# Attention scores on four row tiles and four PSUM banks, with the eight batches written out

### What is the reference?

```python
x = _ln(src) * (1.0 + scale) + shift
q = (x @ Wq + bq).reshape(B, S, N_HEAD, HEAD_DIM).transpose(0, 2, 1, 3)
k = (x @ Wk + bk).reshape(B, S, N_HEAD, HEAD_DIM).transpose(0, 2, 1, 3)
v = (x @ Wv + bv).reshape(B, S, N_HEAD, HEAD_DIM).transpose(0, 2, 1, 3)
scores = jnp.einsum('bhqd,bhkd->bhqk', q / math.sqrt(HEAD_DIM), k)
scores = scores + attention_bias
scores = jnp.where(src_mask, -jnp.inf, scores.astype(jnp.float32))
probs = jax.nn.softmax(scores, axis=-1).astype(v.dtype)
ctx = jnp.einsum('bhqk,bhkd->bhqd', probs, v)
ctx = ctx.transpose(0, 2, 1, 3).reshape(B, S, D)
x = x + (ctx @ Wo + bo)
```

### Which lines change?

Scores of four heads are made at a time, in four banks and on four row tiles (32 rows each), so a block has twelve matmuls where there were two blocks of six. PSUM has eight banks: the two more come from the context bank, whose result now goes to `pS[1]` one row tile at a time and is copied four times a chunk, and from the projection banks (two are left, `pS[0]` is lent to some transposes of x). The assignment of banks and the units at which the side work is placed change with it, v's transposition moves to the chunk that uses it, the copy of vT moves from ScalarE to VectorE, and `pv` gets a second buffer. `batches` loses its loop.

```diff
-        pv, invx = y[:, 0], y[:, 1]
+        pv, invx = [y[:, 0], sb("pv1", [P, S])[:, :]], y[:, 1]
...
-        pS = [ps(f"score{s}") for s in range(2)]
+        pS = [ps(f"score{s}") for s in range(HC)]
         pT = [ps(f"probT{s}") for s in range(2)]
-        pC = ps("ctx")
-        pJ = [ps(f"proj{s}") for s in range(3)]
+        pJ = [ps(f"proj{s}") for s in range(2)] + [pS[0]]
...
         def batches(eng, body):
-            body(0, 0, False, True, NU)
-            with eng.Fori(0, (B - 2) // 2) as i:
-                body(i * 2 + 1, 1, True, True, NU)
-                body(i * 2 + 2, 0, True, True, NU)
-            body(B - 1, 1, True, False, NU)
+            for n in range(B):
+                body(n, n % 2, n > 0, n < B - 1, NU)
             body(B, 0, True, False, TAIL)
...
-            def copy_ctx(n, c):
-                act.wait_ge(s_pv, n * NG + (c + 1) * R)
-                wait_count(act, s_cl, n * C + c)
-                act.activation(pv, pC[:, :], ACT.Copy).then_inc(s_cc, 1)
+            def copy_ctx(n, g):
+                c, r = divmod(g, R)
+                act.wait_ge(s_pv, n * NG + g + 1)
+                if r == 0:
+                    wait_count(act, s_cl, n * C + c - 1)
+                act.activation(pv[c % 2][:, r * P:(r + 1) * P], pS[1][:, 0:P], ACT.Copy).then_inc(s_cc, 1)
...
-                    if it == 2 and (prev or c > 0) and (cur or c == 0):
-                        copy_ctx(n, c - 1)
+                    if u % HC == 1 and (prev or u > 5) and (cur or u <= 5):
+                        copy_ctx(n, (u - 9) // HC)
...
-            def scores(n, p):
-                c, r, j = p // (UC // 2), p // 2 % R, p % 2 * 2
-                if p % (UC // 2) == 0:
+            def scores(n, g):
+                c, r = divmod(g, R)
+                if r == 0:
                     pe.wait_ge(s_ql, n * C + c + 1)
                     pe.wait_ge(s_kl, n * C + c + 1)
-                wait_count(pe, s_max, n * NU + 2 * p)
-                masked = p % NP in ON_PE
+                wait_count(pe, s_max, n * NU + HC * g)
+                wait_count(pe, s_cc, n * NG + g - 2)
+                pair = 2 * g % NP
...
                 for k, (q, key) in enumerate(parts):
-                    for s in range(2):
-                        rows = slice((j + s) * HD, (j + s + 1) * HD)
-                        mm = pe.matmul(pS[s][:, :], q[rows, r * P:(r + 1) * P], key[rows, :], start=k == 0 and not masked, stop=k == 2)
+                    for j in range(HC):
+                        rows = slice(j * HD, (j + 1) * HD)
+                        mm = pe.matmul(pS[j][:, :], q[rows, r * P:(r + 1) * P], key[rows, :], start=k == 0 and not masked[j], stop=k == 2)
                 mm.then_inc(s_qk, 1)
...
-            def values(n, g):
+            def values(n, u, cur):
+                g = (u - 8) // HC
                 c, r = divmod(g, R)
+                wait_count(pe, s_max, n * NU + (u + 2 if cur else 0))
+                wait_count(pe, s_cc, n * NG + g)
...
-                        mm = pe.matmul(pC[d, r * P:(r + 1) * P], v[c % 2][:, k, d], probT[g % 2][:, j, k, :], start=k == 0, stop=k == R - 1)
+                        mm = pe.matmul(pS[1][d, 0:P], v[c % 2][:, k, d], probT[g % 2][:, j, k, :], start=k == 0, stop=k == R - 1)
                 mm.then_inc(s_pv, 1)
...
-                    if cur and u % 2 == 0 and (u + 2 < NU or nxt):
-                        scores(n, u // 2 + 1)
+                    if cur and u % HC == 2 and (u + 2 < NU or nxt):
+                        if nxt and u in (42, 46, 50):
+                            pe.wait_ge(s_xl, (n + 1) * C + {42: 1, 46: 3, 50: 4}[u])
+                        scores(n, (u + 2) // HC)
...
-                    if u % HC == 1 and (prev or u > 1) and (cur or u == 1):
-                        values(n, (u - 5) // HC)
+                    if u % HC == 0 and (prev or u > 4) and (cur or u <= 4):
+                        values(n, u, cur)
...
-                dve.tensor_tensor_reduce(t, t, pS[u % 2][:, :], -1.0, 3.0e38, ALU.add, ALU.min, nmax[:, u % 4:u % 4 + 1]).then_inc(s_max, 1)
+                dve.tensor_tensor_reduce(t, t, pS[u % HC][:, :], -1.0, 3.0e38, ALU.add, ALU.min, nmax[:, u % 4:u % 4 + 1]).then_inc(s_max, 1)
```

More of the change, by code:

```diff
@@ L604, in attention @@
         s_wr, s_div, s_y = sem("vT_copied"), sem("chunk_divided"), sem("y_part_added")
-        s_qk = sem("score_pairs_done")
+        s_qk = sem("four_scores_done")
         s_max = sem("scores_summed")
@@ L616, in attention @@
         s_st = [sem(f"row{r}_stored") for r in range(R)]
-        uses = [("q", 1, 0), ("k", 1, 1), ("i", -1, 2), ("w", 1, 0), ("y", (-1, 0), 1), ("v", 1, 2), ("y", (-1, 1), 0), ("y", (-1, 2), 1), ("y", (-1, 3), 2),
[4 rows of a table removed]
+        uses = [("v", 0, 1), ("q", 1, 0), ("k", 1, 1), ("i", -1, 0), ("w", 1, 0), ("y", (-1, 0), 0), ("y", (-1, 1), 1), ("y", (-1, 2), 0), ("y", (-1, 3), 1),
[4 rows of a table added]
         at = {(kind, c): k for k, (kind, c, _) in enumerate(uses)}
@@ L633, in present @@
                 return prev if c[0] < 0 else cur
+            if kind == "v":
+                return cur and (prev or c > 0)
             if kind == "i" and c < 0:
@@ L668, in scores_read @@
         def scores_read(eng, n, c):
-            wait_count(eng, s_qk, n * NP + (c - 1) * (UC // 2))
+            wait_count(eng, s_qk, n * NG + (c - 1) * R)
         @blk.sync
@@ L681, in load_bias @@
                 sp.dma_start(bias[i % NB][:, :, :], a["fside_Bx16xSxS_0"][ds(m, 1), h:h + 2, r * P:(r + 1) * P, :].rearrange("a h p k -> (a p) h k")).then_inc(s_bias[i % NB], 16)
-            row_out, row_in = (14, 16, 18, 19), (17, 20, 22, 23)
+            row_out, row_in = (15, 16, 17, 18), (18, 19, 20, 21)
             def load_x(n, slot, r):
@@ L775, in make_mask @@
                     pool.wait_ge(s_bm, n * NM)
-                    pool.wait_ge(s_qk, (n - 1) * NP + max(ON_PE) + 1)
+                    pool.wait_ge(s_qk, (n - 1) * NG + max(ON_PE) // 2 + 1)
                 pool.sem_inc(s_passed, 1)
@@ L786, in add_mask @@
                                    ALU.add).then_inc(s_bm, 1)
-            scale_shift_at = (32, 33, 34, 35, 36, 37, 38, 39)
+            scale_shift_at = (29, 30, 31, 32, 33, 34, 35, 36)
             pool.wait_ge(s_id, 2)
@@ L811, in body @@
                         add_mask(m, i)
-                    if nxt and u == 29:
+                    if nxt and u == 27:
                         power(n + 1)
@@ L819, in body @@
                                          inv[:, :, :].rearrange("p j r -> p r j").unsqueeze(3).to_broadcast([P, R, HC, HD])).then_inc(s_invx, 1)
-                    if it == 7 and (prev or c > 0) and (cur or c == 0):
+                    if it == 8 and (prev or c > 0) and (cur or c == 0):
                         k = (c - 1) % 2
@@ L824, in body @@
                         pool.sem_inc(s_passed, 1)
-                        pool.tensor_copy(cH[k][:, :], pv).then_inc(s_ch, 1)
+                        pool.tensor_copy(cH[k][:, :], pv[k]).then_inc(s_ch, 1)
                         pool.wait_ge(s_ch, n * C + c)
-                        pool.tensor_tensor(cL[k][:, :], pv, f32(cH[k][:, :]), ALU.subtract).then_inc(s_cl, 1)
+                        pool.tensor_tensor(cL[k][:, :], pv[k], f32(cH[k][:, :]), ALU.subtract).then_inc(s_cl, 1)
                     if nxt and u in scale_shift_at:
@@ L863, in k_high @@
                 act.activation(kH[c % 2][:, :], bank_of("k", c or C)[:, :], ACT.Identity, bias=bc[:, 1, c % C:c % C + 1]).then_inc(s_kh, 1)
[L865 to L868, removed]
             def copy_v(n, c):
@@ L872, in copy_v @@
                 wait_count(act, s_pv, n * NG + (c - 1) * R)
-                act.activation(v[c % 2][:, :, :].rearrange("p k d -> p (k d)"), bank_of("v", c or C)[:, :], ACT.Copy).then_inc(s_vc, 1)
+                act.activation(v[c % 2][:, :, :].rearrange("p k d -> p (k d)"), bank_of("v", c)[:, :], ACT.Copy).then_inc(s_vc, 1)
             def exp(n, u):
@@ L908, in _ @@
             weights_high(2)
-            copy_vT(0, 0)
             copy_v(0, 0)
@@ L912, in _ @@
             weights_high(3)
-            x_at = {42: 0, 43: 1, 47: 2, 50: 3}
+            x_at = {40: 0, 43: 1, 44: 2, 48: 3}
             def body(n, slot, prev, nxt, units):
@@ L930, in body @@
                         k_high(n, c + 1)
[L931 to L936, removed]
+                    if it == 3 and cur and (prev or c > 0):
+                        copy_v(n, c)
+                    if nxt and 28 <= u < 28 + R:
+                        xhat(n + 1, 1 - slot, u - 28)
                     if nxt and u in x_at:
@@ L948, in bank @@
                 for other, d, place in reversed(uses[:k]):
-                    if place == home and present(other, d, cur, prev, nxt):
+                    if place == home and (present(other, d, cur, prev, nxt) or other == "v" and is_first(n)):
                         pe.wait_ge(bank_read[other], reads_before(other, d, n))
@@ L957, in first_bank @@
```

(86 more changed lines are left out.)

### What does the profiler show before the change?

One profiled execution on the slowest core, in us unless ns is written; L12 is line 12 of the kernel. 1 busy time (PEld: TensorE's weight loads), 2 busy tenths in 40 slices (PEclk: granted clock), 3 DMA queues, 4 the chain that ended last, 5 costly groups with the idle time before them and its releaser, 6 DMA issues. The chain is left out here.

```text
span 3004.6 us, 50513 instructions
## 1 busy us (share of the span) xinstructions
PE 2781.7 (93%) x17072; PEld 2102.8 (70%) x17088; DVE 1739.5 (58%) x3468; ACT 977.1 (33%) x1968; POOL 1028.6 (34%) x741
## 2 busy tenths in 40 slices
PE   6967999999999999969999999999689999999997
PEld 2425676767777776747787887888567777777775
DVE  8955666656566666656544444443566655665653
ACT  1215666656565666631111111111112111112111
POOL 1004676666666676553101101110332222222210
PEclk9987999999999999989999999999899999999998
DMA  4234453535344453433100000000443333333321
GB/s 163 106 104 154 135 173 123 175 110 172 129 159 154 130 174 121 149 117 99 43 29 15 15 29 29 29 3 12 126 153 95 116 113 108 102 118 105 95 63 35
DMA packets 212679, 306.49 MB, mean 102 GB/s; under 512 B 14266, under 2 KB 93178, under 8 KB 209722
## 3 DMA queue, kind: packets, MB, share of 16 engines
q1 hardware_dynamic: 210682, 299.88, 30.8%
q0 software_dynamic: 1728, 3.16, 0.4%
HBM read 268.94 MB, written 34.05 MB: 101 GB/s over the span
## 5 line engine op out<-in xcount | busy, mean ns | idle before, releaser
L785 POOL TENSOR_TENSOR at_bias<-at_bias,at_mask 128x1024 f32<-128x1024 f32 x224 | 480.1, 2146 | 318.4 <-DMA at_bias<-in_fside_Bx16xSxS 317.3
L1146 DVE CUSTOM_DVE_ANT_0 at_bias<-at_bias,at_bank_score 128x512 f32<-128x512 f32 x512 | 337.6, 685 | 370.2 <-PE at_bank_score L1020 313.5
L882 ACT ACTIVATE at_y<-at_bias,at_nmax 128x512 f32<-128x512 f32 x512 | 364.9, 715 | 54.0 <-PE at_bank_probT L1027 27.0
L1532 POOL TENSOR_SCALAR expert_WH<-expert_stage 128x1024 fp32r<-128x1024 f32 x128 | 165.5, 1293 | 511.0 <-PE expert_bank_out L98 313.0
L1027 PEld LDWEIGHTS at_bank_probT<-at_ident,at_y 128*128 128x128 f32 x2048 | 237.3, 142 | 126.5 <-issue 94.0
L1027 PE MATMUL at_bank_probT<-at_ident,at_y 128*128 128x128 f32 x2048 | 324.5, 282 | 0.0
L1866 DVE CAST ff_gH<-ff_g 128x512 fp32r<-128x512 f32 x128 | 69.4, 542 | 391.9 <-ACT ff_g L1605 391.7
L1605 ACT ACTIVATE expert_g<-expert_bank_hid,expert_b1c 128x512 f32<-128x512 f32 x128 | 88.3, 690 | 622.4 <-PE expert_bank_hid L98 622.4
L1605 ACT ACTIVATE ff_g<-ff_bank_hid,ff_b1c 128x512 f32<-128x512 f32 x128 | 88.3, 689 | 613.7 <-PE ff_bank_hid L98 613.7
L890 ACT ACTIVATE at_probT<-at_bank_probT 128x512 f32<-128x512 f32 x256 | 153.5, 600 | 313.2 <-PE at_bank_probT L1027 313.2
L96 PE MATMUL expert_bank_out<-expert_WH,expert_gH 128*128 128x512 f32 x512 | 204.7, 400 | 19.7 <-DVE expert_gL L1868 19.6
(11 more groups left out here) (319 smaller groups left out, 5876.0 us busy)
## 6 DMA issues: line engine op xcount, KB each, us to landing
at_bias<-in_fside_Bx16xSxS SPq DMA_DIRECT2D x256, 512.0 KB, 3.4
expert_stage<-in_L_cond_Wi SPq DMA_DIRECT2D x128, 256.0 KB, 2.7
expert_stage<-in_L_cond_Wo SPq DMA_DIRECT2D x128, 256.0 KB, 2.9
st_f<-in_x SPq DMA_DIRECT2D x8, 1024.0 KB, 7.0
x_after_layer<-st_y SPq DMA_DIRECT2D x8, 1024.0 KB, 4.8
at_x<-x_after_layer SPq DMA_DIRECT2D x32, 256.0 KB, 4.6
x_after_attention<-at_x SPq DMA_DIRECT2D x32, 256.0 KB, 2.2
ff_x<-x_after_attention SPq DMA_DIRECT2D x32, 256.0 KB, 3.9
```

Source lines behind the costliest of these rows:

```text
L785: pool.tensor_tensor(bias[i % NB][:, :, :], bias[i % NB][:, :, :], mask[:, i // 2 % R, :].unsqueeze(1).to_broadcast([P, 2, S]), ALU.add).t ...
L882: act.activation(prob[u % 2][:, :], bias[u // 2 % NB][:, u % 2, :], ACT.Exp, scale=-1.0, bias=nmax[:, u % 4:u % 4 + 1], accum_out=sums[:, ...
L1146: dve.tensor_tensor_reduce(t, t, pS[u % 2][:, :], -1.0, 3.0e38, ALU.add, ALU.min, nmax[:, u % 4:u % 4 + 1]).then_inc(s_max, 1)
L1532: pool.tensor_scalar(WH[:, f, :], stage[f % 2][:, :], 1.0, 0.0, ALU.mult, ALU.add).then_inc(s_wh, 1)
```

### What were the times without the change?

| | before |
|---|---|
| time, median of 3 runs | 3007.31 us |
| the profiled execution's own time | 3006.29 us |
| its span in the profile | 3004.6 us |
| TensorE matmul busy | 2781.7 us (93%) |
| VectorE busy | 1739.5 us (58%) |
| GpSimd busy | 1028.6 us (34%) |
| ScalarE busy | 977.1 us (33%) |
| granted TensorE clock, mean | 0.972 of full speed |
| first and last score weight load | 259.3 and 1318.8 us |

### What was predicted before the run?

The prediction took TensorE to bound attention, busy 115 to 118 of every 120 us. It summed 114 + 15 - 45 = 84 us gained, giving 2923 us, range 2875 to 2985.

### Did it help?

Faster: a run takes 4.4% less time than it did.

| | before | after |
|---|---|---|
| time, median | 3007.38 us (4 runs, 3006.18 to 3019.0) | 2875.9 us (4 runs, 2875.56 to 2877.43) |
| span of the profiled execution | 3004.6 us | 2873.8 us |
| first to last start of a score matmul | 259.3 to 1319.0 us | 260.9 to 1182.1 us |
| TensorE's waits from the first scores to the end of attention, sum of the lists below | 32.2 us | 17.6 us |
| granted clock, mean | 0.972 | 0.974 |

The ratio is 0.9556 (95% interval 0.9532 to 0.9579): 131.5 us faster by the medians, 127 to 141 us by the interval. From first to last score start attention is 138.5 us shorter; the parts ahead of it and behind it took 7.7 us longer, so that the span is 130.8 us shorter.

A forecast was written before the change was run, and what follows sets the result against it.

The forecast's parts named there:

- 0.89 us, 114 us: Attention scores on TensorE: four heads pass in about the 0.89 us of two, 128 of 256 blocks vanish, 114 us at most.
- I take back 0.35 us a block, 45 us: Attention: summing four banks and the context's ScalarE copy before the next block cost about 0.35 us a block, 45 us.
- 15 us for the loop: Attention's batch loop: removing its turns and waits that compare with register values gains 15 us for six batches.
- The 5 us a batch: Attention's looped batches: loop code takes perhaps 5 us a batch, estimated from unit times and about 11 us of projections.
- The strongest way to the other side: Attention: the chain closes in every block, over 8.5 us instead of 7.4; about 3025 us; slower by over 0.2%: chance 0.10.

### Why the gain was larger than predicted

The prediction said 2923 us, range 2875 to 2985; the kernel took 2875.9 us, at the very edge, and by the paired ratio (0.9556 of 3007.3 is 2873.8) just below it. The gain was 131.5 us where 84 were forecast. The direction and the main cause were right. Three terms of the sum were not.

**Main cause: half as many blocks of scores on TensorE, the engine that bounds attention.** A block of twelve matmuls on four strips of 32 partitions holds TensorE for 0.90 us, as long as the block of six matmuls for two heads did, and there are 128 in place of 256. With the same twelve matmuls on two strips of 64 partitions a block took 1.60 us and the kernel 2954.7 us: of the gain 79 us hang on four strips running at once. Against a kernel that kept its 256 two-head blocks, but was written out and had its old waits removed (2977.1 us), the change gains 101 us; 129.2 against 116.5 us a batch is 12.7 us, 0.79 us for each block saved. The prediction had set 0.89 us, 114 us, as the most that could be won. That term stands. The 22 us beside the 79 have a measured price, too: twelve matmuls in one block on two strips took 1.60 us, where two blocks of six took 2 x 0.89, and 0.18 us in 128 places is 23 us.

**"I take back 0.35 us a block, 45 us", for a chain of scores, sum, exponential, transposes and context copy: this is the step that failed.** Only 13 of the 114 us were given back. Making each context copy's release 0.27 us later in all 128 places changed the time by 0.8 us (2876.7 us), so the chain, of which this copy is the last link, is not what paces the blocks. The prediction's own figures had said it: near 6 us of VectorE and 0.9 us for the block against a period of 7.4 us, which leaves slack, and a chain with slack costs nothing. The 45 us were a margin for doubt, booked as a cost. The waits of TensorE for that chain come to some 16 us in all of attention, where the two-head kernel without its old waits had 5 us for its sums; that is most of the 13.

**A term was missing, the second step that failed: waits that the kernel before had and that the kernel after has not.** In the kernel before TensorE waited 19.9 us in 14 places, twice a batch, for a projection bank that held transposed x, and behind some of these stops it ran for a while at 1.2 instead of 2.4 GHz. With the low part of x (what the high part of the split leaves) taken one unit earlier, in a kernel with two-head blocks and the batches written out, these waits and the falls of the clock within the batches went away and the kernel took 2977.1 us, 27 us less than the kernel before beside it (3004.2 us); the batches written out alone had given nothing. The prediction counted what the change adds in waits and not what it removes, though the kernel before's own list of waits showed them. That the new assignment of banks is what removed them is read from the edit and from the list after, not from a run of its own.

**"15 us for the loop": nothing in the kernel before, about right in the kernel after.** Writing out the batches alone gave nothing (3003.1 against 3002.7 us, ratio 0.9987 to 1.0011). Putting the loop back under the four strips cost 19.6 us (2895.5 us): its two turns between iterations stop TensorE for 3.9 and 3.5 us and leave it in part at half clock, and the batches that hold them last 124.2 and 124.6 us against 116.5. In the kernel before the two turns cost less: 2.2 us of standstill with a granted clock of 0.67 over the 10 us behind it, and 1.6 us with the clock at 1.00. Written out, its six batches did take 8.3 us less in the trace, but 3.8 us were lost ahead of them and 2.0 us behind them; why is open. The 5 us a batch do not come out of the prediction's own figures: 2.11 us a unit over the first 412, and 2.08 over the last 100 with the 11 us for the missing projections, differ by under 2 us a batch; and both stretches hold waits for x.

The sum as measured: about 0 for the written-out batches, 27 us for the waits for x with the clock behind them, 101 us for the blocks net of the new waits, 128 us together beside the 131.5 us measured. These are differences between neighbouring kernels, so they must nearly add up, and another order of the steps would share the gain out otherwise: under the four strips the written-out batches are worth the 19.6 us. The traces place the gain: from first to last score the same three steps shorten attention by 8.6, 27.2 and 102.7 us, 138.5 in all, of which 7.7 us were lost again outside attention. Behind the last score the kernel before took 1685.6 us and every other kernel here 1689 to 1694 us; why is open.

**"The strongest way to the other side": a chain of over 8.5 us a block.** It did not come near: a block comes every 7.3 us in the mean (116.5 / 16), with TensorE busy for 119 of 120 us.

### What carries over to other kernels?

Where a matmul contracts over 32 partitions and the matrix engine bounds the stage, try four of them side by side first, and price it by the blocks that vanish. A new chain of dependences that is shorter than the period cost little here (13 us where 45 were booked): book it near zero, and test it with a small added delay. List the bounding engine's present waits, too, and ask of each whether the change leaves it in place; where the clock falls behind some of the stops, waits cost more than their length (18.2 us of them in the written-out kernel were worth some 27 us).

### What did the runs show of the hardware?

The order of matmuls in the program did not matter across row strips: with heads 2 and 3 written behind all matmuls of heads 0 and 1, the four strips still started together and the block took 0.91 us, the kernel 2878.2 us. What mattered was their number: on two strips of 64 partitions the same twelve matmuls took 1.60 us.

A loop turn is not free on TensorE even where TensorE bounds the stage: it stood 2.2 and 1.6 us at the turns of one kernel and 3.9 and 3.5 us in another. Behind the turns of 2.2 and 3.9 us the granted clock was 0.67 and 0.70 over a stretch of 10 us, behind that of 1.6 us 1.00.

A single stop of 1.8 us was at times enough for the clock to fall to its lower level (0.83 in the mean over the 10 us around it), and one of 1.05 us in the same batch left it at 1.00.
